# Attention: the second addition of a block's exponentials by an accumulating DMA

**Trace summary.** One profiled execution on the slowest core, in us unless ns is written; L12 is line 12 of the kernel. 1 busy time (PEld: TensorE's weight loads), 2 busy tenths in 40 slices (PEclk: granted clock), 3 DMA queues, 4 the chain that ended last, 5 costly groups with the idle time before them and its releaser, 6 DMA issues. The chain is left out here.

```text
span 3728.9 us, 46366 instructions
## 1 busy us (share of the span) xinstructions
PE 3570.7 (96%) x17948; PEld 2316.9 (62%) x17948; DVE 2573.0 (69%) x3503; ACT 1935.2 (52%) x1992; POOL 1780.7 (48%) x744
## 2 busy tenths in 40 slices
PE   8999999999999999888998999999999887999999
PEld 6788778655555455346876455555554475788887
DVE  3222344587887878456996777878785465899998
ACT  2112322455555555533972655555566321677776
POOL 2111122489989999600000989998998320100001
PEclk9999999999999999998998999999999999899999
DMA  7777776533333333045977433333331100999998
GB/s 277 255 231 226 243 245 196 175 83 78 89 89 78 82 91 80 1 175 211 362 306 217 114 91 80 78 91 91 74 85 30 52 1 12 349 376 373 380 370 306
DMA packets 249721, 628.45 MB, mean 169 GB/s; under 512 B 43632, under 2 KB 137872, under 8 KB 194976
## 3 DMA queue, kind: packets, MB, share of 16 engines
q1 hardware_dynamic: 210720, 552.08, 45.5%
q10 hardware_dynamic: 36864, 67.13, 4.9%
q0 software_dynamic: 1920, 6.29, 0.5%
HBM read 488.46 MB, written 136.87 MB: 168 GB/s over the span
## 5 line engine op out<-in xcount | busy, mean ns | idle before, releaser
L761 DVE TENSOR_REDUCE maxima<-psum 128x1 f32<-128x512 f32 x2048 | 1288.8, 682 | 348.3 <-PE psum L756 345.1
L878 ACT ACTIVATE pt<-psum 128x1024 f32<-128x1024 f32 x1024 | 1018.5, 1025 | 665.6 <-PE psum L781 660.0
L892 POOL TENSOR_TENSOR exp_sums<-pt 128x1024 f32<-128x1024 f32 x342 | 816.9, 2389 | 292.6 <-ACT pt L878 147.9
L756 PE MATMUL psum<-ks,first_q 96*128 96x512 f32 x2048 | 800.6, 433 | 14.4 <-PEq L87 5.2
L895 POOL TENSOR_TENSOR exp_sums<-exp_sums,pt 128x1024 f32<-128x1024 f32 x310 | 737.5, 2379 | 45.9 <-ACT pt L878 1.6
L795 PE MATMUL psum<-pt,vs 128*32 128x512 f32 x4096 | 675.4, 599 | 4.7 <-issue 2.3
L799 PE MATMUL psum<-exp_sums,constants 128*32 128x512 f32 x1408 | 671.2, 599 | 0.0
L756 PEld LDWEIGHTS psum<-ks,first_q 96*128 96x128 f32 x2048 | 387.2, 189 | 453.1 <-DVE maxima L761 300.4
L781 PE MATMUL psum<-qs,ks 97*128 97x512 f32 x2048 | 650.0, 401 | 15.2 <-ACT pt L878 15.2
L1585 DVE TENSOR_TENSOR moe_cut<-moe_raw,moe_cut 128x2048 fp32r<-128x2048 f32 x244 | 556.7, 2290 | 54.8 <-ACT moe_cut L1581 49.3
L1581 ACT CAST moe_cut<-moe_raw 128x2048 fp32r<-128x2048 f32 x244 | 468.8, 1924 | 49.3 <-PE psum L97 45.4
(11 more groups left out here) (329 smaller groups left out, 4430.5 us busy)
## 6 DMA issues: line engine op xcount, KB each, us to landing
moe_raw<-in_moe_w SPq DMA_DIRECT2D x244, 1024.0 KB, 7.9
ks<-k_parts SPq DMA_DIRECT2D x384, 256.0 KB, 4.5
k_parts<-kparts ACTq DMA_DIRECT2D x256, 256.0 KB, 4.3
cx<-in_ctx SPq DMA_DIRECT2D x32, 1024.0 KB, 6.2
vs<-v_heads SPq DMA_DIRECT2D x32, 1024.0 KB, 5.3
v_heads<-vrow SPq DMA_DIRECT2D x25, 1024.0 KB, 5.1
late_context<-cparts SPq DMA_DIRECT2D x28, 512.0 KB, 11.7
late_parts<-late_context SPq DMA_DIRECT2D x28, 512.0 KB, 5.1
```

The lines of the kernel that those rows point to most:

```text
L756: pe.matmul(self.c.bank[self.FIRST_BANK + k % 3], self.first_q[s][:, t * P:(t + 1) * P], self.ks[s][part][0:3 * DH, at:at + CHUNK], start= ...
L761: dve.tensor_reduce(self.maxima[:, h % 2, i % TT, i // TT:i // TT + 1], self.c.bank[self.FIRST_BANK + k % 3], X, ALU.max).then_inc(*self.f ...
L878: act.activation(self.pt[:, self.slot(h, b) + i:self.slot(h, b) + i + 2, :], self.c.psum[:, at:at + 2, :], ACT.Exp).then_inc(*self.exp.up())
L892: engine.tensor_tensor(to, self.pt[:, slot:slot + R, :], self.pt[:, slot + R:slot + 2 * R, :], ALU.add).then_inc(*signal.up())
```

**Starting point.**

- time, median of 2: 3734.94 us
- the profiled execution's own time: 3730.72 us
- its span in the profile: 3728.9 us
- PE busy: 3570.7 us (96%)
- DVE busy: 2573.0 us (69%)
- ACT busy: 1935.2 us (52%)
- POOL busy: 1780.7 us (48%)
- first additions on Pool (L892): 342, 816.9 us, 2389 ns each
- second additions on Pool (L895): 310, 737.5 us, 2379 ns each

**Reference program.**

```python
q, k, v = (split_heads(a @ W + b) for a, W, b in ...)      # 16 heads of depth 32
scores = jnp.einsum('bhqd,bhkd->bhqk', q, k) / jnp.sqrt(32)
attn = jax.nn.softmax(scores, axis=-1)                     # over 8192 keys
out = jnp.einsum('bhqk,bhkd->bhqd', attn, v)
x = x + merge_heads(out) @ W_O + b_O
```

**Modification.** For a block with more than four tiles that Pool sums, Pool makes the first addition as before. The second is an accumulating DMA, SBUF to SBUF, 512 KB: it adds the block's last two tiles to the two tiles of sums in place. Pool issues it, after the first addition and the block's exponentials, and the weighing waits for its landing on one of two semaphores.

```diff
     def sums_to(self, h, b):
 
         mine = self.on_vector(h, b)
-        n = sum(self.adds(j) for i in range(h + 1) for j in range(len(self.BLOCKS)) if (i, j) <= (h, b) and self.on_vector(i, j) == mine)
+        if self.by_dma(h, b):
+            g = h * len(self.BLOCKS) + b
+            return self.sum_in[g % 2].at(sum(self.by_dma(*divmod(j, len(self.BLOCKS))) for j in range(g % 2, g + 1, 2)))
+        n = sum(self.adds(j) - self.by_dma(i, j) for i in range(h + 1) for j in range(len(self.BLOCKS)) if (i, j) <= (h, b) and self.on_vector(i, j) == mine)
         return (self.sum_dve if mine else self.sum_pool).at(n)
+
+    def by_dma(self, h, b):
+
+        return self.adds(b) > 1 and not self.on_vector(h, b)
...
+            self.sum_in = c.pool_landings("sum_in_0 sum_in_1")
...
+    def add_by_dma(self, pool, h, b):
+        g, slot, R = h * len(self.BLOCKS) + b, self.slot(h, b), self.ROUNDS
+        pool.wait_ge(*self.sum_pool.at(self.sum_pool.total - self.sum_pool.base))
+        pool.wait_ge(*self.exp.at((h * KT + self.BLOCKS[b][-1] + 1) // 2))
+        if self.sum_in[g % 2].total:
+            pool.wait_ge(*self.sum_in[g % 2].all())
+        pool.dma_start(self.sums[:, g % 2], self.pt[:, slot + 2 * R:slot + 3 * R, :], accum_op=ALU.add).then_inc(*self.sum_in[g % 2].up())
...
                 if not self.on_vector(h, b):
-                    for n in range(self.adds(b)):
-                        self.add_up(pool, h, b, n, self.sum_pool)
+                    self.add_up(pool, h, b, 0, self.sum_pool)
+                    if self.by_dma(h, b):
+                        self.add_by_dma(pool, h, b)
```

**After the run.** New time over old: 1.1189, so slower.

The changed kernel takes 4179.20 us (median of two runs, 4178.57 to 4179.83), 444 us more than before: the ratio is 1.1189, with a 95% interval of 1.1171 to 1.1207. The profiled execution has a span of 4176.7 us, 447.8 us more than before.

A forecast was written before the change was run, and what follows sets the result against it. TensorE was taken to bound the attention stage; a DMA 0.96 us too late, 0.48 us a block over 310 blocks, adds about 150 us to about 3735, hence 3885 us, 8 times in 10 between 3725 and 4220.

The forecast's parts named there:

- TensorE sets the pace and Pool's saved time buys nothing: Attention stage: TensorE is busy 99.91 of 100 us, so the 2.4 us taken from Pool gain nothing by themselves.
- The chain of one block: Attention: from a block's first addition to the reading of its sums; the second addition may last 5.44 us.
- A chain of 6.4 us: Attention: the accumulating DMA was estimated at 6.4 us, between 5.9 and 7.6, thus 0.96 us too late.
- may add more: Attention: loads of keys sharing the queues may add to the 335 us loss at 7.6 us; given no size.
- A delay of t costs t/2 per block: Attention: two blocks share the two buffers of sums, so 0.96 us late costs 0.48 us for each of 310 blocks.
- TensorE's clock: Attention: TensorE was read as running at full granted clock; the sum had no term for a slower one.
- The price of reading the destination: Accumulating DMA of 512 KB: reading the destination too adds up to 1.7 us, giving 7.6 us.

**Why the prediction was right in direction and wrong in size.**

The forecast was 3885 us, slower by 150; measured were 4179.20 us, slower by 444, inside the range of 3725 to 4220.

**TensorE sets the pace and Pool's saved time buys nothing: right.** Pool lost 464 us of busy time. With the DMA issued as before but nobody waiting for it, and the second addition left out of the sums, the kernel took 3731.20 us against 3734.83 for the kernel before, measured beside it: a ratio of 0.9989.

**The chain of one block, from its first addition to the reading of its sums, is what can cost: right.** TensorE waited 319.3 us for landings, where its weighing had been preceded by 4.7 us of idle time before. The run in which nobody waits shows no other cost: its queues carried the additions and the loads, and in a stretch of the attention TensorE was busy 300 of 300 us.

**A chain of 6.4 us from the end of the first addition to the landing: near as a median, wrong as a description.** The median landing is 6.0 us after an issue that follows the first addition by 0.30. But alone the DMA lands in 4.5 us, inside the slack of 5.44 us that the forecast read between the end of the first addition and the reading of the sums. It is late where loads of keys and values share the queues, up to 12.6 us: such a load was in flight beside 195 of the 208 landings that came too late for this slack. With most of those loads left out (heads 2 to 15 used the keys and values of heads 0 and 1), the median landing was 4.6 us, the waits 59.2 us and the time 3800.98 us: 378 of the 444 us hang on the meeting of the two. The forecast said that the loads "may add more" and left them out of its sum. That its 6.4 lies near the median of 6.3 (0.30 and 6.0) is in part luck: its price came from a transfer that ran beside other loads in another stage, and the loads of this stage, which bring the chain from 4.8 us alone to 6.3, are the ones that it left out.

On this the Trainium skill, in "DMA: Bandwidth & Descriptors", section "Issuing engines are not separate DMA queues", says that DMAs from SyncE, ScalarE and GpSimd all end on the same 16 DMA engines and interleave there. The trace agrees: in 6 us of it the loads took 39.4% of the 16 engines' time and the additions 67.7%. In the 4 us ahead of these the loads took 97.5%, and an addition that had been issued just before took 0.0%; it landed after 11.0 us.

**A delay of t costs t/2 per block: the step that failed.** The forecast priced one even delay of 0.96 us at 0.48 us for each of 310 blocks, 150 us. In the trace the delays are uneven. After 0.30 us of issue, 5.14 us of the slack are left; 208 of the 310 landings exceed this, by 414 us in all, which is 1.33 us a block where 0.96 stood. TensorE waits 319.3 us, 0.77 of that excess and not half. A late landing is charged nearly in full where TensorE did not wait for the block before (235.5 us of waits on 252.5 us of excess, 106 landings), and at less than half where it did (68.5 on 161.0 us, 102 landings), since that wait has moved the next reading back as well. Half for every block would need all blocks to be late alike. Per block the waits are 319.3 / 310 = 1.03 us.

**TensorE's clock: put at nothing, and the second part of what the sum lacked.** In the longer waits the clock falls to 1.2 GHz for a while (a mean of 0.82 over the 6 us that hold most of a wait of 4.76 us, and of 0.61 over the next 6), and the matmuls that follow are slower: a weighing matmul took 1042 ns in the mean in the stretches at 1.2 GHz and 604 at 2.4. TensorE was busy for 371 us at the lower level, against 97 us before; if all of the added 274 us ran at 604/1042 of the full speed, an estimate of 115 us was lost to the clock. TensorE's busy time rose by 124.2 us for the same instructions, 0.40 us a block. Where the waits were few and short, as without the loads, the busy time was 3571.5 us, as before (3570.7).

The sum by the trace is thus 319.3 + 124.2 = 443.5 us, 1.43 us a block, where 150 us and 0.48 stood. The main cause: TensorE weighs the blocks in order and waits, 319.3 us in all, for a transfer that shares the queues with bulk loads, and two buffers of sums leave it too little slack. That more slack takes most of the loss away was shown with a third buffer of sums: the landings stayed between 4.5 and 12.5 us, the waits fell to 90.6 us, the time to 3878.34 us.

**The price of reading the destination: right, but of less weight.** It was put at up to 1.7 us. A plain copy of the same 512 KB, put in place of the accumulation, landed in 2.8 us at the least, the accumulation in 4.5. With the copy, the kernel still took 4003.28 us.

**What to carry to other kernels.**

A DMA put on a chain that another engine waits for in order is to be priced by its late landings under the traffic of that stage, not by a typical one: compare each burst of loads with the slack, and charge the excess of a late landing nearly in full unless the block before it was waited for too. Add what TensorE's clock loses in the longer waits: here that was 0.39 us on each us of wait, with the third buffer 0.50, and without the loads, where the waits were few and short, next to nothing. If the work must go to a DMA, first give its result more slack, with another buffer: that took 301 of the 444 us away, where the shorter transfer of a plain copy took 176. Even so the kernel took 3878.34 us, more than with both additions on Pool.

**What the hardware showed.**

- An accumulating DMA of 512 KB from SBUF to SBUF lands in 4.5 us alone, a plain copy of the same bytes in 2.8; Pool's instruction takes 877 ns in the median for the addition and 555 for the copy.
- With no other DMA in flight, the packets of such an addition began 1.4 us after its issue and it landed 3.1 us later (medians of 25). The one that landed after 11.0 us, beside loads of keys, had its packets begin after 4.9 us and took 6.1 us more.
- The Trainium skill, in "DMA: Bandwidth & Descriptors", section "Anatomy of one DMA — SWDGE (gpsimd) path", fits 2.0 us and bytes / 436e3 for a transfer that GpSimd describes; for 512 KB this gives an estimate of 3.2 us. The plain copy was somewhat faster here, with 2.8; the accumulation took 1.3 us more than that estimate.
- DMA queues that were busy 0.84 of the time did not slow TensorE measurably: where nobody waited for their transfers it was busy 300.00 of 300 us at full clock, and the kernel took 3731.20 us against 3734.83 before.
